# Two PixArt-like transformer layers: the halves of the softmax shift by reductions, and new orders of the five engines

### Which function is being tuned?

```python
# layer 0: adaptive norms, rotary positions; layer 1: shift/scale/gate from c, biases
xn = modulate(ln(x), cond); q, k, v = split(xn @ qkv)
x = x + softmax(rope(q) @ rope(k).T * scale) @ v @ out
xn = norm(x); q = xn @ q_w; k, v = ctx @ k_w, ctx @ v_w
x = x + softmax(q @ k.T * scale) @ v @ ca_out      # 224 x 750 scores per head
xn = modulate(ln(x), cond)
x = x + gelu(xn @ w1 + b1) @ w2 + b2
```

### What does the change do?

The three tiles `mx`, `mx2` and `mhl` become one, `shift`, with 53 float32 per head and tile of queries, read as bfloat16 through `halves`. The top is element 97 of the bfloat16 view (the upper half of float32 element 48, whose lower half is zero), the low rest is element 98 (in float32 element 49), the maximum is float32 element 52, and the maxima of the two halves of the keys are 50 and 51. Top and rest are made by `tensor_reduce` with `negate`, so the constant rows are 1 and no longer -1. In the cross-attention "mt" reads the two half maxima itself and no longer waits for "mr"; "mb" does. The transposed stack has 99 rows and no longer 98, and row 96 is zero.

Besides, all orders are new. The steps are the same apart from these: TensorE has 41 dummies and no longer 34 (2 and no longer 3 among the first eight steps), and VectorE makes two more low parts of main weights and one more of context weights, GpSimd as many fewer. The queue of SyncE now begins with three context weights (C) ahead of the first context load (X), and the other two context loads come behind three more weights and the two tables (T).

```diff
-STACKM = STACK + 2
+TOP, LOW, PAIR, MAX, SHIFT = 97, 98, 50, 52, 53
+STACKM = LOW + 1
...
     SP=
-CXXXCTTCCCCkxwwCcwwwwwwwwwwwLLwLLLLLLCLLLLwwwwwwLwLLLLLLLLLLLwwCCZw
+CCCXCCCTTXXwxckwCwwwwwCwwLwwLwwwLLLLLwLLLLLCwwwwwwLLLLLLLLLLLLwZww
...
     PE=
-XzXzXzXXXFFFFVVVVxxFVffffVkkkFmmkfmfkkkmkFtFmsfmtfssskkkkvmmvttmmm
+XXXzXzXXFFFVVFxxVVVfffFkkkkfmFmVmmkkfkkfmmFmtmtfssssFkkkktftmmvssv
...
     DVE=
-cccccceWEdelEldeJJqqqnqqEnqqqQexxXdfhEfdfhFFJJjfjhheFEFdmejqEjmmfh
+WWccccccellEdeqEnndqJJqqeEqqqqQwxxXdweEfhFfhFdjjJJefhfFhmmFtEjeTjd
...
     ACT=
-WKccccccWKWWWWKCWVCVVwVxxwwwVwCCfwfkwwkkVkffwwWkkkkwCCtfwsftssskkk
+WWKccccccWWWWCCWKVwwVxwwxVVwKKVCffCwkkkwwwkfwwfWwkkVkkfCCttfWssskC
...
     POOL=
-WWWWWllWwxwwwwwwWwwwwwwwwwwwwllxwWwWwWwLwwWwwwllwxwwwwwwWWwwwwwwwl
+WWWWllxWwwwwwwwwWwwwwwwwwllxwwwWWwwLwwWWwwwllwxwwwwwwWWwwllwwxwwww
...
@@ -394,7 +396,8 @@
         vts = sb("vts", [TP, TT, D])
         pt_all = sb("pt", [P, 2, HG, 2, N])
         picks = pt_all[:, 0].rearrange("p h k n -> p (h k n)")[:, 0:HG * 7 * HD]
-        mx, mx2, mhl = sb("mx", [TP, HG, TT]), sb("mx2", [TP, HG, TT, 2]), sb("mhl", [TP, HG, TT, STACKM], BF16)
+        shift = sb("shift", [TP, HG, TT, SHIFT])
+        halves = shift.bitcast(BF16)
         rec = sb("rec", [P, 2, N])
 
         hid = qst.rearrange("p a h n -> p (a h n)")
@@ -733,7 +736,7 @@
                     for j in (2 * half, 2 * half + 1):
                         for q in range(TT):
                             c0 = (j % 2) * N + q * TP
-                            mm = pe.matmul(to[0:STACKM, c0:c0 + TP], mhl[:, j, q, :], ident_bf[0:TP, 0:TP], start=True, stop=True)
+                            mm = pe.matmul(to[0:STACKM, c0:c0 + TP], halves[:, j, q, 0:STACKM], ident_bf[0:TP, 0:TP], start=True, stop=True)
                     mm.then_inc(s.shift_full, 1)
                 elif kind == "s":
                     _, p, g, c, j = e
@@ -798,7 +801,7 @@
         def _(dve):
             dve.memset(mod[:, 4, 0], 1.0).then_inc(s.dve_const, 1)
             dve.memset(mod[:, 4, 1], 0.0).then_inc(s.dve_const, 1)
-            dve.memset(mhl[:], 0.0).then_inc(s.dve_const, 1)
+            dve.memset(shift[:], 0.0).then_inc(s.dve_const, 1)
             dve.wait_ge(s.dve_const, 3)
 
             for e in events["DVE"]:
@@ -974,37 +977,39 @@
                     b = bank(("m", p, g, u))
                     cross = p % 3 == 1
                     per = 4 * HG if cross else HG
-                    half = 2 * u // per
                     if u % (per // 2) == 0:
-                        last = ago(("mb", p, g, half), 2)
+                        last = ago(("mb", p, g, 2 * u // per), 2)
                         if last:
                             dve.wait_ge(s.m_ready, at(last))
                     dve.wait_ge(s.max_full, at(("m", p, g, u)))
                     if cross:
-                        dve.tensor_reduce(mx2[:, u // 4, u // 2 % 2, u % 2:u % 2 + 1], b[0:TP, 0:HALF], AX.X, ALU.max).then_inc(s.max_free, 1)
+                        to = PAIR + u % 2
+                        dve.tensor_reduce(shift[:, u // 4, u // 2 % 2, to:to + 1], b[0:TP, 0:HALF], AX.X, ALU.max).then_inc(s.max_free, 1)
                     else:
-                        dve.tensor_reduce(mx[:, u, :], b[0:TP, 0:2 * N].rearrange("p (a n) -> p a n", a=2), AX.X, ALU.max).then_inc(s.max_free, 1)
+                        dve.tensor_reduce(shift[:, u, :, MAX], b[0:TP, 0:2 * N].rearrange("p (a n) -> p a n", a=2), AX.X, ALU.max).then_inc(s.max_free, 1)
                 elif kind == "mr":
                     _, p, g, half = e
                     hs = slice(2 * half, 2 * half + 2)
                     dve.wait_ge(s.max_free, at(("mx", p, g, 2 * HG * (half + 1) - 1)))
-                    dve.tensor_tensor(mx[:, hs, :], mx2[:, hs, :, 0], mx2[:, hs, :, 1], ALU.max).then_inc(s.m_rows, 1)
+                    dve.tensor_reduce(shift[:, hs, :, MAX], shift[:, hs, :, PAIR:PAIR + 2], AX.X, ALU.max).then_inc(s.m_rows, 1)
                 elif kind == "mt":
+                    _, p, g, half = e
+                    hs = slice(2 * half, 2 * half + 2)
+                    cross = p % 3 == 1
+                    dve.wait_ge(s.max_free, at(("mx", p, g, (2 * HG if cross else HG // 2) * (half + 1) - 1)))
+                    last = ago(("t", p, g, half), 2)
+                    if last:
+                        dve.wait_ge(s.shift_full, at(last))
+                    of = slice(PAIR, PAIR + 2) if cross else slice(MAX, MAX + 1)
+                    dve.tensor_reduce(halves[:, hs, :, TOP], shift[:, hs, :, of], AX.X, ALU.max, negate=True).then_inc(s.m_top, 1)
+                elif kind == "mb":
                     _, p, g, half = e
                     hs = slice(2 * half, 2 * half + 2)
                     if p % 3 == 1:
                         dve.wait_ge(s.m_rows, at(("mr", p, g, half)))
-                    else:
-                        dve.wait_ge(s.max_free, at(("mx", p, g, HG // 2 * (half + 1) - 1)))
-                    last = ago(("t", p, g, half), 2)
-                    if last:
-                        dve.wait_ge(s.shift_full, at(last))
-                    dve.tensor_copy(mhl[:, hs, :, STACK], mx[:, hs, :]).then_inc(s.m_top, 1)
-                elif kind == "mb":
-                    _, p, g, half = e
-                    hs = slice(2 * half, 2 * half + 2)
                     dve.wait_ge(s.m_top, at(("mt", p, g, half)))
-                    dve.tensor_tensor(mhl[:, hs, :, STACK + 1], mx[:, hs, :], mhl[:, hs, :, STACK], ALU.subtract).then_inc(s.m_ready, 1)
+                    with nc.allow_low_precision(reason="the lower half of a shift"):
+                        dve.tensor_reduce(halves[:, hs, :, LOW], shift[:, hs, :, TOP // 2:MAX + 1:MAX - TOP // 2], AX.X, ALU.add, negate=True).then_inc(s.m_ready, 1)
                 elif kind == "rec":
                     _, p, g = e
                     dve.wait_ge(s.av_done, at(("a", p, g, CT // 2 - 1 if p % 3 == 1 else 0)))
@@ -1196,7 +1201,7 @@
             pool.tensor_copy(ident_bf[:], ident[:]).then_inc(s.const, 1)
 
             pool.wait_ge(s.const, 8)
-            pool.memset(f32(last_stack[STACK:STACKM, 0:2 * NC]), -1.0).then_inc(s.const, 1)
+            pool.memset(f32(last_stack[STACK:STACKM, 0:2 * NC]), 1.0).then_inc(s.const, 1)
             pool.wait_ge(s.const, CONSTS)
 
             def rstd(mv_, rs_, eps_, nh, sem, var, value, done):
```

More of the change, by code:

```diff
@@ L107 @@
     SP="""
-CXXXCTTCCCCkxwwCcwwwwwwwwwwwLLwLLLLLLCLLLLwwwwwwLwLLLLLLLLLLLwwCCZwCCCwwwwwwwwwwwwwwwwwCCwwwwZwLwwwLLwwLLLwwbwwwwwwwwwwwwwwwwwwwwwwwwwwwwwwwwwwwwwwLww
-wwwwwwLLLLwwLLLLwwwLLwwwwwwLLLwwLLwwwLLwwCLwwwwwwbwLLwLLwLZwLwwLLwwZwLLLwwwbwwwwbwwwwwwwwwwwwwwwwwwwwwOO
+CCCXCCCTTXXwxckwCwwwwwCwwLwwLwwwLLLLLwLLLLLCwwwwwwLLLLLLLLLLLLwZwwwwwwwwwwwwwwwLwwLwwwwZCwwwwCCwwCwLLwwwwLCLbwwwwwwwwwwwwwwwwwwwwwCwwwwwwwwwwwwwwwwwww
+wwwwwwwLLLLLLLLwLwwwwwLLwLLwwwwwLLwLwwbwLwwwLLLCLwwwLLLwwwwZwwLLLwwwZLLbwLwwwwbwwwwwwwwwwwwwwwwwwwwwwwOO
@@ L110 @@
 """,
     PE="""
[L112 to L115, removed]
+XXXzXzXXFFFVVFxxVVVfffFkkkkfmFmVmmkkfkkfmmFmtmtfssssFkkkktftmmvssvskskkmkmtmmmamtstssstassssaayyyyzzzzzzzzzzzxzxzzzffzfzkzzzmmmzkmzmmmmmfmmmmmkmmmtkms
@@ L116 @@
+mmmzztmmszssmsmmmmamsssmmksksmssammmmmtamtmsmmssmsssssmammsssmkmsmammttmkmmmassmsmsmmssmmsamsmtmsmssssastasssssssasssXXaaXXyXXyyyFFxxzFuuuuDDuDDuuFDDu
+uDuuDDuDuDuuDuDDDDVVxxFfffkkkfkmfkkmmkkmvmmmtfkssmtvsskkftkmmtfmskssskkmkamtmmgsstFsmstastsassVayyyyVVxxVffkkzmmmmkmmmmmFmkmmmmfmmmmFtmmtmmssmssmsmkss
+mmamsssmssammmmmktmftmmsasmssmmmsssmsammssmmkmkssmammmtmammtsmmmsszsmmssmmssssmmmasttassssssssaasssssaayyyygzzzzzzxxzzzzzuuuuuDDDuuDDuuDuuDuuDDDDDuuuD
+DDD
 """,
     DVE="""
-cccccceWEdelEldeJJqqqnqqEnqqqQexxXdfhEfdfhFFJJjfjhheFEFdmejqEjmmfhtmTFdfethJJmTjEFmjfhfhtFFeqqdTqmmEtjjTdJmmmtqTqqmmtmTqtTmmotTOoDqoqOODDoOqDJqrrllnQn
@@ L119 @@
-qxxXqqfhFfjhFfjmmmmmmmmmMmtTmmmmmmMhtTmmmmmmmFfmjMhmFtmmmTmjmmmMmtmTmmmmmmmmmmMtomTmmmOmmMDtTmmmmmmmmmmmmmmLMMttTTLLLqLqLoNNNNNoNOccODowODDccccrrllQnn
-xxXwuuqquqquqJuwwuquuqwwquqJQwbuwuqquwwwquqwuquwquwwrrwllnnWxxXjwwjjwjQmmtJTJmmjtwTjmmmqmtTqqqtTqqgjjmmtmmtTTmGmmmttTToqbOooqOODJDoDODrrllnnJxxXjjmmmm
-mmmmmMmmtmTmmmjmjMtJTmmmmmmmgmmMJmmtmmmTmmmMmtmTmmmmmmMtmmmmmmmToMOtDTmmmmmmmmmmmmMmmmmMttTTobOoODoDODrrllnnxxXGuwwuuuwwwwwwwuuuwuwwuuwuuwwwuuuubrr
+WWccccccellEdeqEnndqJJqqeEqqqqQwxxXdweEfhFfhFdjjJJefhfFhmmFtEjeTjdEmmdfhtTFfmjJJhmmFmetjtEfThTdFeqJmfhmFqqEdqjjqqtJTmmmmttTTmmtToqqOoQODoDOoDODqqrrlln
@@ L122 @@
+nqxxXqqfhFfjhfhFFmmmmmmjmmmtmMmmTmmmmmtMmTmjmmmmmmmmtqmmmmfMhmTqtMFLmTmmmmjmmmmommmmOmmmMttMTTLmmDqmmmmmmmmmMtmLTmmmmtMTLLLooNwNNONcNNQcOoDODDccccrrll
+nnxxXwquuqwqwquubwuqqquJuwwqquqQwwuwJuuwwwqwwuqqwwquuquuWqwrrllnnxxXjwjwwjJJjmmmwmtjTtTQmmqjmmtqqqTtgqTmmjjmtqmtTqTmmtomGTmtOTboDoOwDODwoODrrllnnJxJxX
+qjjmmmmmmmmmmmJmmtMmmjmTMtmTmmmmmmmtmmJMTmmgwmmmmMtmTmmjmmmmmmmommmMmmmtOTtDmMTmmmmmmmmmmmmmmmtMtTMTooOObDoDODrrllnnxxXGwwuuuuuuuwwuwwuwwwwuuuuwuuubrr
 """,
     ACT="""
```

(22 more changed lines are left out.)

### What did one profiled run look like?

How to read it: one execution, slowest core, us unless ns; L and a number is a source line. 1 busy time by engine, 2 the same in 40 slices (tenths; PEclk the granted TensorE clock), 3 DMA queues, 4 the chain that set the end, 5 groups by cost and what they waited for, 6 DMA issues and landing times.

```text
span 443.8 us, 9173 instructions; the slowest of 8 cores (427.8 to 443.8 us)
## 1 busy us (share of the span) xinstructions
PE 417.4 (94%) x3282; PEld 349.0 (79%) x3282; DVE 329.7 (74%) x747; ACT 259.5 (58%) x524; POOL 140.2 (32%) x141
## 2 busy tenths in 40 slices
PE   4999999999999999999899899989999899889995
PEld 3989999766877777798788798967887677678883
DVE  2686898999997899864967759697699874655254
ACT  6724467873465666475765368863448568166670
POOL 4526260243205005356622621123342200340530
PEclk9988888888888888999999899999999899969998
DMA  7988446834587000228899926920463700414621
GB/s 220 312 282 211 124 131 190 249 110 118 167 200 191 11 1 25 72 77 237 234 263 235 213 80 181 289 66 1 139 154 107 189 1 1 120 40 148 215 97 42
DMA packets 32492, 63.71 MB, mean 144 GB/s; under 512 B 4192, under 2 KB 4192, under 8 KB 32448
## 3 DMA queue, kind: packets, MB, share of 16 engines
q1 hardware_dynamic: 32448, 63.13, 51.4%
HBM read 54.97 MB, written 3.53 MB: 132 GB/s over the span
## 4 chain that ended last, share of the span: by engine, by line
PE 77%; DVE 12%; DMA 5%; POOL 2%; issue 2%; SPq 1%; ACT 1%; DVEq 0%
PE ps L65 15%; PE ps L67 14%; PE ps L66 14%; PE ps L747 7%; PE ps L765 6%; PE ps L768 6%; PE ps L721 4%; PE ps L656 4%; DVE sb_mx L984 3%; DMA sb_raw<-main 3%; DMA sb_ctx_raw<-ctx 2%; PE ps L736 2%; PE ps L725 1%; PE ps L633 1%; DVE sb_xa L857 1%
## 5 line engine op out<-in xcount | busy, mean ns | idle before, releaser
L1214 POOL TENSOR_TENSOR sb_w_lo_parts<-sb_raw,sb_w_hi_parts 128x512 fp32r<-128x512 f32 x76 | 99.4, 1321 | 208.7 <-ACT sb_w_hi_parts L1068 208.6
L1068 ACT ACTIVATE sb_w_hi_parts<-sb_raw 128x512 fp32r<-128x512 f32 x112 | 67.4, 627 | 27.8 <-DMA sb_raw<-main 16.6
L1157 ACT ACTIVATE sb_pt<-ps 125x448 f32<-125x448 f32 (+1 forms) x128 | 61.8, 547 | 30.2 <-PE ps L747 24.1
L984 DVE TENSOR_REDUCE sb_mx<-ps 112x1 f32<-112x376 f32 x128 | 61.8, 539 | 8.3 <-PE ps L721 7.8
L65 PE MATMUL ps<-sb_xh,sb_w_hi_parts 128*128 128x224 f32 x224 | 64.3, 287 | 2.9 <-DVE sb_w_lo_parts L810 1.6
L66 PE MATMUL ps<-sb_xl,sb_w_hi_parts 128*128 128x224 f32 x224 | 63.9, 285 | 0.0
L67 PE MATMUL ps<-sb_xh,sb_w_lo_parts 128*128 128x224 f32 x224 | 63.8, 285 | 0.0
L65 PEld LDWEIGHTS ps<-sb_xh,sb_w_hi_parts 128*128 128x128 f32 x224 | 45.4, 203 | 5.8 <-issue 2.9
L66 PEld LDWEIGHTS ps<-sb_xl,sb_w_hi_parts 128*128 128x128 f32 x224 | 45.5, 203 | 0.9
L67 PEld LDWEIGHTS ps<-sb_xh,sb_w_lo_parts 128*128 128x128 f32 x224 | 45.5, 203 | 0.0
L747 PE MATMUL ps<-sb_qst,sb_kstc 98*125 98x224 f32 (+1 forms) x256 | 42.4, 292 | 0.0
(11 more groups left out here) (132 smaller groups left out, 963.3 us busy)
## 6 DMA issues: line engine op xcount, KB each, us to landing
sb_raw<-main SPq DMA_DIRECT2D x160, 256.0 KB, 4.8
sb_kstc<-sb_srck SPq DMA_DIRECT2D x48, 93.8 KB, 3.6
sb_kstc<-kflat SPq DMA_DIRECT2D x12, 375.0 KB, 6.5
sb_raw<-ctxw SPq DMA_DIRECT2D x16, 256.0 KB, 5.7
kflat<-sb_srck SPq DMA_DIRECT2D x4, 750.0 KB, 5.4
sb_row_bias<-rows SPq DMA_DIRECT2D x4, 256.0 KB, 7.6
sb_ctx_raw<-ctx SPq DMA_DIRECT2D x1, 768.0 KB, 8.7
sb_ctx_raw<-ctx SPq DMA_DIRECT2D x1, 512.0 KB, 5.7
```

Of the source, the lines that this page charges most:

```text
L984: dve.tensor_reduce(mx2[:, u // 4, u // 2 % 2, u % 2:u % 2 + 1], b[0:TP, 0:HALF], AX.X, ALU.max).then_inc(s.max_free, 1)
L1068: act.activation(split_chunk(c)[0], raw(i), ACT.Copy).then_inc(s.w_hi, 1)
L1157: act.activation(probs(p, g, c)[:, j, :, :], bank(("s", p, g, c, j))[0:kp, 0:2 * N].rearrange("p (a n) -> p a n", a=2), ACT.Exp, scale=SCA ...
L1214: pool.tensor_tensor(lo, raw(i), f32(hi), ALU.subtract).then_inc(s.w_lo_pool, 1)
```

### How long did it take before?

| | before |
|---|---|
| time, median of 3 runs | 447.38 us |
| the profiled execution: its time, span of its slowest core | 445.54 us, 443.8 us |
| spans of the 8 cores | 427.8 to 443.8 us |
| TensorE busy (matmuls) | 417.4 us, 94% |
| VectorE busy | 329.7 us, 74% |
| ScalarE busy | 259.5 us, 58% |
| GpSimd busy | 140.2 us, 32% |
| chain that ended last | TensorE 77%, VectorE 12%, DMA 5%, GpSimd 2% |
| "mr" L991, 16 times | 5.2 us busy, mean 330 ns |
| "mt" L1002, 32 times | 10.0 us busy, mean 320 ns |
| "mb" L1007, 32 times | 10.3 us busy, mean 330 ns |
| row maxima L984, 128 times | 61.8 us busy, mean 539 ns |

### What did the forecast say?

The prediction took TensorE to bound the kernel at the low clock, with VectorE setting the pace at full clock. Its sum was 447.4 - 4 - 3 = 440.4 us, given as 440 us, range 428 to 449.

### Did it help?

The kernel now needs 1.2% less time.

The changed kernel takes 445.23 us (median of 12 runs, 440.66 to 446.36), the kernel before, beside it, 449.11 us (12 runs, 444.63 to 450.65). The ratio is 0.9875 with a 95% interval of 0.9838 to 0.9912: 1.25% faster. It is taken over the fast runs alone, those in which neither half of the chip's cores lagged behind the other; the medians of all runs stand at 0.991.

What follows compares the result with a forecast made beforehand.

Steps and rivals of the forecast that it cites:

- 4 us for the small operations: Behind the maxima on VectorE: at most TensorE's 5.2 us of waits lie on the path at low clock; 4 us counted.
- 3 us for the new orders: TensorE's start: the new orders begin with fewer dummies but have seven more in all; 3 us saved.
- The forecast of 14.1 us: VectorE's 80 small operations behind the maxima: from 25.5 us to 14.1 at 176 ns each, freeing 11 us.
- at the low clock TensorE sets the pace and at the full clock VectorE: Cross attention, 80 to 120 us: TensorE busy 37.57 of 40 us at 0.81; VectorE busy 38.77 at 1.00.
- the way to the other side: Low clock hides VectorE savings, late context loads delay first projections 2 to 4 us: 451 us; chance 0.15 slower by over 1%.
- a calmer start keeps the clock up: At TensorE's start: if the clock stays up in all cores, 430 us is to be had, widening the range downwards.

### Why was the prediction right, and where a step of it missed?

The time forecast was 440 us with a range of 428 to 449; it came out at 445.23 us, faster by 1.25%. The direction is right. Of the sum, 4 us for the small operations and 3 us for the new orders, the first term is right in its cause and was too small, and the second is wrong. The medians moved by 3.9 us and not by 7.

**The main cause of the gain are the reductions.** The old operations behind the maxima read two operands or copied, and in 16 of 80 cases on a core had to sit out an operation of GpSimd, for up to 1,271 ns. As reductions they took at most 182 ns on any core, also while GpSimd worked, and the 80 fell from 25.5 to 13.0 us. The forecast of 14.1 us was 1.1 us off. With these reductions alone, in the old orders, the kernel took 440.69 us against 446.2 before on the same chip: 5.5 us, where the forecast counted 4. With the old operations back in the new orders it took 445.05 us, which its runs can't tell from 446.2.

**Where they count was told half right.** It was said that at the low clock TensorE sets the pace and at the full clock VectorE. Of two cores with the same clock history, before and with the reductions alone, the first layer's attentions at 0.81 became 1.6 us shorter for 4.2 us less of small operations, and the second layer's at 1.00 became 5.1 us shorter for 7.8 us less. That agrees, though the first layer also had less to gain. But the 4 us were counted as waits of TensorE for the last small operation while the clock is low. Of the 5.2 us of these waits on the slowest core only 1.9 us lay in the first layer's attentions, at 0.81, and 3.3 us in the second layer's, at 1.00. For the second layer, where most of the saving came, nothing was counted apart, so it is partly luck that the 4 us came near the 5.5.

**The step that failed is the 3 us for the new orders.** They brought nothing that the runs resolve, and in company with the reductions they cost. Among cores with a mean clock from 0.915 to 0.96 the median span was 440.2 us before, 439.5 with the orders alone, 431.9 with the reductions alone, and 439.1 with both but six dummies less, all on one chip; with both in full it was 437.9 us, in another session. So on top of the reductions the orders lose 6 to 7 us. The reason was named in the forecast, but only as the way to the other side and at 2 to 4 us: context loads put behind weights delay the first projections. They did so by 6.5 us (13.3 to 19.8 us on core 0). On cores of the same clock history the first self attention ended at 110.5 us where with the reductions alone it ended at 103.2, and the faster second layer gives back only 2 us of it (60.5 against 61.7 us in its self attention, and 52.3 against 53.2 in its feed-forward part).

**The hope that a calmer start keeps the clock up didn't come true.** The number of dummies among the first steps fell from three to two, but the transposes and dummies still run without a gap into the first projection. Before, 45 of 160 cores had a mean clock of 0.96 or more, that is, were without the long stretch at 0.81; after, 4 of 96. How much of that fall is the change's isn't shown: the orders alone and the change with six later dummies left out start in the same way, and together they had 26 of 112, where the kernel before had 31 of 104 on the same chip. As each run is as slow as its slowest core, this costs less than it seems: in all runs of before, too, the slowest core was one at the low clock. It caps what a change can bring. With a pause of 1.4 to 1.6 us ahead of the first projection and two dummies less there, in the otherwise changed kernel, 36 of 40 cores were without the stretch, and their median span was 423.0 us. With the first loads in the old sequence, which makes a pause of 2.1 to 3.5 us and an earlier start, 38 of 40 were, at 419.1 us, and the kernel took 428.5 us against 446.2 before on the same chip.

**What stays open.** Why the low clock stays away isn't settled, nor that the pause by itself does it. With the pause of the old loads filled by twelve dummies the stretch came in 10 of 32 cores, where it came in 2 of 40 with that pause and in 58 of 80 with the start of the changed kernel, so the sequence of the loads or the work around the start has a part of its own. A start at half clock is no protection: before, the slowest core ran the first four matmuls of the dense stretch 0.31 us apart, at 1.2 GHz, where they are 0.17 us apart at 2.4 GHz, and was at 0.81 from 21.8 us on all the same. What brings the second stretch at 0.81, which begins between 376 and 395 us, wasn't tried apart.

### What carries over to other kernels?

An operation on 112x4 elements can take 1.2 us when it shares VectorE's time with long operations of GpSimd: compare its median with its maximum, and lay the two timelines side by side; a form that doesn't contend, here a reduction (a cast with one input did wait), is worth more than its own few ns. Judge an order of loads by when the first dense work starts, not only by how it continues. And with a time that is the slowest of eight cores, compare cores of the same clock: one pair at the low clock hides both a gain and a loss of 5 us, and in these runs the order of work in the first 20 us changed how often that clock came. Count such cores beside each other on one chip: the same start gave 4 of 96 cores without the stretch in one session and 26 of 112 in another.

### What did the runs show of the hardware that was not expected?

- The granted clock falls to 0.81 by pairs of cores and not by dies: in one execution of the kernel before cores 4 and 5 had mean clocks of 0.987 and 0.978 and cores 6 and 7 of 0.923 and 0.919. The Trainium skill, "TensorE: Matmul & The Clock Gate", section "Seeing it yourself", tells of a limiter that takes a whole die to 13/16 once three of its cores run dense matmuls, and holds it while the load lasts. The level agrees (0.81), the extent does not, and the measurement decides.
- The stretch has nearly the same length in all profiled executions, 159 to 165 us, and then ends by itself with TensorE as busy as before: core 0 after was at 0.81 in 160 to 180 us with TensorE busy 20.00 of 20 us, and at 1.00 from 187.5 us on without a pause.
- A pause of 1.4 to 3.5 us just ahead of the first dense stretch went with its absence in 74 of 80 cores; with the start of the changed kernel and no pause, 30 of 208 cores were without it (4 of 96, 22 of 80 and 4 of 32). Within one kernel the difference between the two histories is 13 to 15 us in the median span (426.9 against 440.1 us before, 423.2 against 437.9 after).
- A cast of 112x4 elements from SBUF to SBUF, with one input, also waited for GpSimd: up to 1,211 ns on core 0 before.
